# Norm roots on ScalarE, half the first norm on GpSimd, and a first projection that holds the tokens

### What does this kernel compute?

```python
h = layernorm(x)                                   # (x - mean) / sqrt(var + 1e-5)
xp = einsum('bld,ed->ble', h, x_proj_w)            # 96 rows: 64 rank, 16 B, 16 C
delta = softplus(xp[..., :64] @ dt_proj_w.T + dt_proj_b)
# scan over tokens, for each feature d and state n:
#   s = exp(delta * -exp(A_log)) * s + delta * B * h ;  y = sum_n s * C
x = x + y + h * D
h = layernorm(x)
x_scale = max(amax(|h|), 1e-6) / 127
x = x + (round(h / x_scale) @ weight_q.T) * x_scale * weight_scale + bias
```

### What was edited?

The reciprocal root of both norms is no longer a power on GpSimd but `Ln` and then `Exp` with scale -0.5 on ScalarE; the square root of the largest squares stays a power on GpSimd, over 4 columns in place of 8. A load of the table set that holds both functions is written after the last softplus of a chunk. Of the four row blocks of a chunk ScalarE normalises the first two and GpSimd the last two. The first projection takes blocks of tokens as stationary operand and moves the 96 columns of weights, so its result has tokens on the partitions: it is copied to a new tile XQ, transposed by PE and copied to XP, and B is copied from it before the transpose. The bias rows go straight from DRAM to the output, without the tile `bib`. All places in the queues are new.

```diff
+    NXP = 2
+    NXA = T - NXP
...
             def put_bias(p):
-                if p == 0:
-                    sp.wait_ge(s_w2, 64)
-                sp.dma_start(of[p * L:(p + 1) * L, :].rearrange("(t p) d -> p t d", p=128),
-                             bib[:, :].unsqueeze(1).broadcast_to([128, T, D])).then_inc(s_bi[p % 2], 16)
+                sp.dma_start(of[p * L:(p + 1) * L, :], bias.partition_broadcast(L)).then_inc(s_bi[p % 2], 16)
...
-            def rstd0(p):
-                gp.wait_ge(s_ep, 2 * p + 2)
+            def shift0(p):
+                gp.wait_ge(s_rs, p + 1)
                 if p >= 1:
-                    gp.wait_ge(s_xn, T * p)
-                gp.tensor_tensor(SM[:, 2, :], SM[:, 0, :], halves[:, 0, :], ALU.pow).then_inc(s_rs, 1)
-                gp.wait_ge(s_rs, 2 * p + 1)
-                gp.tensor_tensor(SM[:, 3, :], SM[:, 2, :], SM[:, 1, :], ALU.mult).then_inc(s_rs, 1)
+                    gp.wait_ge(s_xn, NXA * p)
+                gp.tensor_tensor(SM[:, 3, :], SM[:, 2, :], SM[:, 1, :], ALU.mult).then_inc(s_sh, 1)
...
+            def xn_p(p, i):
+                j = NXA + i
+                if i == 0:
+                    gp.wait_ge(s_sh, p + 1)
+                    if p >= 2:
+                        gp.wait_ge(s_tb, 4 * NS * (p - 1))
+                gp.tensor_scalar(XN[p % 2][:, j, :], X[p % NX][:, j, :], SM[:, 2, j:j + 1], SM[:, 3, j:j + 1],
+                                 ALU.mult, ALU.add).then_inc(s_xnp, 1)
...
-                gp.wait_ge(s_pv, p + 1)
-                if p == END:
-                    gp.tensor_tensor(RO[:, 0, :], PW[:, 0, :], halves[:, 0, :], ALU.pow).then_inc(s_pw, 1)
-                    gp.wait_ge(s_am, p + T)
-                    gp.tensor_tensor(RO[:, 1, :], PW[:, 1, :], halves[:, 1, :], ALU.pow).then_inc(s_as, 1)
-                    gp.wait_ge(s_pw, 1)
-                else:
-                    gp.wait_ge(s_am, p + 1)
-                    gp.tensor_tensor(RO[:, :, :], PW[:, :, :], halves[:, :, :], ALU.pow).then_inc(s_as, 1)
+                gp.wait_ge(s_am, p + (T if p == END else 1))
+                gp.tensor_tensor(RO[:, 1, :], PW[:, 1, :], halves[:, :], ALU.pow).then_inc(s_as, 1)
                 gp.wait_ge(s_as, p + 1)
+                gp.wait_ge(s_pv, p + 1)
...
-            def eps0(p):
+            def log0(p):
...
-                act.activation(SM[:, 0, :], MV[:, :, 1], ACT.Copy, bias=1e-5).then_inc(s_ep, 1)
+                act.activation(SM[:, 0, :], MV[:, :, 1], ACT.Ln, bias=eps[:, 0:1]).then_inc(s_ep, 1)
                 act.activation(SM[:, 1, :], MV[:, :, 0], ACT.Copy, scale=-1.0).then_inc(s_ep, 1)
+
+            def rstd0(p):
+                act.wait_ge(s_ep, 2 * p + 2)
                 if p >= 1:
+                    act.wait_ge(s_xn, NXA * p)
+                    act.wait_ge(s_xnp, NXP * p)
+                act.activation(SM[:, 2, :], SM[:, 0, :], ACT.Exp, scale=-0.5).then_inc(s_rs, 1)
...
-                act.activation(PW[:, 0, :], SX[:, 2, :], ACT.Copy, bias=1e-5, scale=1.0 / D ** 3).then_inc(s_pv, 1)
+                act.activation(PW[:, 0, :], SX[:, 2, :], ACT.Ln, bias=eps[:, 0:1], scale=1.0 / D ** 3).then_inc(s_lv, 1)
                 act.activation(SX[:, 1, :], SX[:, 0, :], ACT.Copy, scale=-1.0 / D).then_inc(s_nm, 1)
+                act.wait_ge(s_lv, p + 1)
+                act.activation(RO[:, 0, :], PW[:, 0, :], ACT.Exp, scale=-0.5).then_inc(s_pv, 1)
...
+            def xq_out(p):
+                act.wait_ge(s_xp, p + 1)
+                if p >= 1:
+                    act.wait_ge(s_bct, p)
+                act.activation(XQ[:, :, :], PM[:, :].rearrange("p (t e) -> p t e", t=T)[:, :, 0:96], ACT.Copy).then_inc(s_xq, 1)
...
             def delta(p, g):
...
+                if g == KB - 1:
+                    act.preload_act_table_set("natural_log_exp_and_others")
...
             def x_p(p, g):
...
-                i = pe.matmul(PM[0:96, :], wxs[:, g, :], XT[:, g, :], start=(g == 0), stop=(g == KB - 1))
+                for j in range(T):
+                    i = pe.matmul(PM[:, j * 128:j * 128 + 96], XT[:, g, j * 128:(j + 1) * 128], wxs[:, g, :],
+                                  start=(g == 0 and j == 0), stop=(g == KB - 1), skip_group_check=True)
...
             def b_c(p):
-                pe.wait_ge(s_xpe, p + 1)
+                pe.wait_ge(s_xq, p + 1)
+                pe.wait_ge(s_bce, p + 1)
                 for j in range(T):
-                    i = pe.transpose(PM[:, j * 128:j * 128 + 96], XP[0:96, j * 128:(j + 1) * 128], idf[0:96, 0:96])
+                    i = pe.transpose(PM[0:96, j * 128:(j + 1) * 128], XQ[:, j, :], idf[:, :])
                 i.then_inc(s_bct, 1)
```

More of the change, by code:

```diff
@@ L7 @@
 PLACES = {
[L8 to L52, removed]
[8 rows of a table removed]
[L61 to L68, removed]
+        "act_b": (-130, -118, -100, -69, -69, -64, -38, -23, 108, 130, 167, 170, 171, 178, 182, 183, 208, 224,
@@ new lines @@
+        231, 233, 312, 313, 376, 378, 387, 394, 432, 445, 454, 476, 477, 479, 599, 623, 641, 644, 671, 674,
+        704, 711, 718, 730, 772, 830),
+        "add_c": (2103,),
+        "add_x": (1050,),
+        "aggr0": (-1502,),
+        "amax": (1408,),
+        "ascale": (1323,),
+        "b_c": (-509,),
+        "bc_out": (-503,),
+        "carry": (40, 127, 237, 297, 314, 422, 434, 487, 509, 617, 692, 714, 820, 892, 921, 972),
+        "centre": (1442, 1459, 1569, 1597),
+        "d_t": (-410, -363, -323, -322),
@@ new lines @@
+        "decay": (-86, -86, -85, -84, -70, -23, -6, 13, 19, 25, 82, 86, 97, 118, 119, 132, 145, 174, 189, 216,
+        242, 249, 277, 290, 291, 315, 324, 346, 361, 383, 401, 413, 420, 429, 437, 439, 452, 480, 489, 489,
+        495, 498, 505, 511, 558, 573, 588, 589, 592, 706, 710, 720, 739, 779, 797, 817, 820, 820, 826, 832,
+        853, 895, 896, 902),
+        "delta": (-403, -365, -342, -308),
+        "dl_t": (-308, -210, -157, -136),
+        "du": (-380, -175, -117, -93),
+        "gather": (1126, 1139, 1154, 1182),
@@ new lines @@
+        "idle": (575, 1138, 1368, 1442),
+        "last_q": (-2290, -2224, -2079, -2038),
+        "load": (-2359,),
+        "load_c": (-542, -213, -1, 25),
+        "load_g": (-687, -591, -587, -447, -69),
+        "log0": (-1192,),
+        "put_bias": (-1214,),
+        "q_mm": (2029, 2060, 2071, 2142),
+        "q_t": (1922, 1981, 1994, 2004),
+        "qt_out": (1922, 1931, 1966, 1977),
+        "rstd0": (-1078,),
+        "scale_a": (2054, 2115, 2153, 2175),
+        "scale_out": (646, 689, 727, 783),
@@ new lines @@
+        "scale_p": (1805, 1842, 1961, 1973),
+        "scales": (1483,),
+        "scan": (-23, -22, -22, -22, 8, 55, 58, 84, 118, 120, 143, 166, 184, 196, 207, 211, 221, 224, 226,
+        249, 251, 265, 277, 279, 281, 287, 291, 318, 328, 328, 341, 351, 354, 354, 356, 357, 358, 364, 385,
+        403, 415, 444, 450, 463, 560, 578, 581, 598, 607, 646, 652, 727, 752, 814, 835, 852, 868, 883, 892,
+        936, 939, 939, 947, 948),
+        "shift0": (-1394,),
+        "square": (1417, 1426, 1449, 1487),
@@ new lines @@
+        "stats0": (-1961, -1744, -1651, -1581),
+        "step": (1346,),
+        "store_c": (-876,),
+        "store_g": (-704,),
[8 rows of a table added]
+        "times_c": (-249, -198, 185, 192, 217, 231, 270, 279, 307, 325, 422, 468, 471, 520, 669, 695),
+        "var1": (1563,),
+        "weights": (-1663,),
+        "x_p": (-577, -551, -548, -541),
+        "x_t": (-783, -764, -699, -606),
+        "xn": (-996, -832),
+        "xn_p": (-1073, -1007),
+        "xp_out": (-483,),
+        "xq_out": (-510,),
+        "xt_out": (-701, -660, -611, -570),
@@ L69 @@
 }
 FIRST = {
[L72 to L98, removed]
+        "act_b": (-715, -585, -536, -534, -526, -458, -436, -308, 15, 91, 99, 100),
+        "aggr0": (-2841,),
+        "b_c": (-3749,),
+        "bc_out": (-3904,),
+        "carry": (4, 162),
+        "d_t": (-3017, -2369, -2214, -1914),
+        "decay": (-763, -700, -379, -373, -341, -169, -132, -100, -69, 24, 27, 56),
+        "delta": (-2658, -2354, -2344, -2340),
@@ new lines @@
+        "dl_t": (-1900, -1795, -1685, -1414),
+        "du": (-2251, -1921, -1785, -848),
+        "load": (-3564,),
+        "load_c": (-594, -497, -228, 333),
+        "load_g": (-1671, -581, -581, -527, -458),
+        "log0": (-7184,),
+        "rstd0": (-5814,),
+        "scan": (-304, -270, -270, -250, -187, -168, -46, 118),
+        "shift0": (-7032,),
+        "stats0": (-4591, -4115, -3945, -3914),
+        "store_c": (-2023,),
+        "store_g": (-2724,),
+        "tb": (-1071, -822, -774, -702, -672, -471, -276, -259),
@@ L99 @@
+        "th": (125, 170, 185, 206),
+        "times_c": (-210, -160),
+        "x_p": (-4276, -4213, -4205, -3958),
+        "x_t": (-9035, -8580, -8386, -7097),
+        "xn": (-5662, -5333),
+        "xn_p": (-5679, -5251),
+        "xp_out": (-2705,),
+        "xq_out": (-3064,),
+        "xt_out": (-4674, -4636, -4610, -4563),
 }
 LAST = {
```

(104 more changed lines are left out.)

### What does the profiler show before the change?

How to read it: one execution, slowest core, us unless ns; L and a number is a source line. 1 busy time by engine, 2 the same in 40 slices (tenths; PEclk the granted TensorE clock), 3 DMA queues, 4 the chain that set the end, 5 groups by cost and what they waited for, 6 DMA issues and landing times.

```text
span 2844.3 us, 59792 instructions
## 1 busy us (share of the span) xinstructions
PE 2798.2 (98%) x22838; PEld 2547.4 (90%) x22900; DVE 2723.5 (96%) x2765; ACT 2741.2 (96%) x4990; POOL 2761.5 (97%) x1041
## 2 busy tenths in 40 slices
PE   7999999999999999999999999999999999999997
PEld 6899999899999998998999999999989999999996
DVE  6999999999999999999999999999999999999995
ACT  7999999999999999999999999999999999999993
POOL 4899999999999999999999999999999999999997
PEclk9999999999999999999999999999999999999999
DMA  5235335444344453354443444533534434444334
GB/s 187 94 105 138 80 108 134 113 120 112 94 120 116 112 138 80 108 136 112 120 113 93 121 117 112 138 80 108 135 113 120 113 94 120 117 112 124 80 93 89
DMA packets 198368, 321.23 MB, mean 113 GB/s; under 512 B 93057, under 2 KB 93057, under 8 KB 181698
## 3 DMA queue, kind: packets, MB, share of 16 engines
q1 hardware_dynamic: 164242, 250.29, 28.0%
q0 software_dynamic: 33840, 67.11, 14.5%
HBM read 212.70 MB, written 104.66 MB: 112 GB/s over the span
## 4 chain that ended last, share of the span: by engine, by line
POOL 54%; issue 38%; PE 5%; DMA 1%; ACT 1%; DVE 1%; SPq 0%; POOLq 0%; DVEq 0%; ACTq 0%
POOL A L470 40%; POOL C L487 5%; POOL C L479 4%; POOL RO L442 2%; PE Y L682 1%; PE PB L657 1%; PE PB L660 1%; POOL SM L417 1%; DVE A L810 1%; DMA out<-X 0%; DMA bib<-in_bias 0%; ACT DB L548 0%; PE Y L678 0%; POOL AM L448 0%; ACT A L526 0%
## 5 line engine op out<-in xcount | busy, mean ns | idle before, releaser
L470 POOL TENSOR_TENSOR A<-A,CB 128x2048 f32<-128x2048 f32 x511 | 2367.3, 4843 | 17.6 <-ACT CAR L533 17.6
L810 DVE TENSOR_TENSOR_SCAN A<-A,CAR,PB 128x512 f32<-128x512 f32 x1536 | 1842.1, 1260 | 35.2 <-PE PB L660 15.5
L526 ACT ACTIVATE A<-DEL,an 128x512 f32<-128x512 f32 x2048 | 1350.4, 714 | 0.4
L682 PE MATMUL Y<-idf,A 128*128 128x128 f32 x8192 | 1115.5, 273 | 8.1 <-POOL A L470 5.7
L682 PEld LDWEIGHTS Y<-idf,A 128*128 128x128 f32 x8192 | 937.9, 141 | 54.6 <-issue 33.6
L548 ACT ACTIVATE DB<-XN,BC 128x512 f32<-128x512 f32 x1408 | 958.0, 714 | 2.9 <-DVE XN L840 2.9
L660 PE MATMUL PB<-idf,DB 128*128 128x128 f32 x5632 | 797.1, 273 | 10.0 <-ACT DB L548 6.2
L660 PEld LDWEIGHTS PB<-idf,DB 128*128 128x128 f32 x5632 | 651.1, 141 | 38.9 <-issue 18.5
L657 PEld LDWEIGHTS PB<-DG,XN 128*128 128x128 f32 x5120 | 618.7, 192 | 54.6 <-issue 48.6
L657 PE MATMUL PB<-DG,XN 128*128 128x128 f32 x5120 | 650.6, 275 | 3.4 <-DVE A L810 3.4
L810 DVE TENSOR_TENSOR_SCAN A<-A,PB 128x512 f32<-128x512 f32 x512 | 589.7, 1203 | 29.5 <-PE PB L657 15.4
(11 more groups left out here) (88 smaller groups left out, 1659.3 us busy)
## 6 DMA issues: line engine op xcount, KB each, us to landing
CB<-c_rows SPq DMA_DIRECT2D x128, 1024.0 KB, 5.4
DG<-b_diag SPq DMA_DIRECT2D x160, 256.0 KB, 2.9
out<-bib SPq DMA_DIRECT2D x32, 1024.0 KB, 6.4
out<-X POOLq DMA_DIRECT2D x32, 1024.0 KB, 11.8
X<-in_x SPq DMA_DIRECT2D x31, 1024.0 KB, 7.5
out<-C POOLq DMA_DIRECT2D x31, 1024.0 KB, 9.1
b_diag<-DG SPq DMA_DIRECT2D x2, 1280.0 KB, 11.9
b_diag<-BC SPq DMA_DIRECT2D x160, 2.0 KB, 10.5
```

Source lines behind the costliest of these rows:

```text
L470: gp.tensor_tensor(A[s % NA][:, :, :], A[s % NA][:, :, :], CB[:, s % (4 * NG), :].unsqueeze(1).broadcast_to([128, KB, L]), ALU.mult).then_ ...
L526: act.activation(A[s % NA][:, g, :], DEL[k % 2][:, g, :], ACT.Exp, scale=an[:, g, n:n + 1])\
L682: i = pe.matmul(Y[j][:, g * 128:(g + 1) * 128], A[s % NA][:, g, j * 128:(j + 1) * 128], idf[:, :], is_transpose=True, start=False, stop=(n ...
L810: dve.tensor_tensor_scan(A[s % NA][:, g, :], A[s % NA][:, g, :], PB[(4 * s + g) % NPB][:, :], init, ALU.mult, ALU.add).then_inc(s_scan, 1)
```

### How fast was the old version?

| | |
|---|---|
| time, median of 2 runs | 2843.99 us (2843.92 to 2844.07) |
| the profiled execution | 2846.0 us |
| its span in the trace | 2844.3 us |
| busy: PE, PE weight load | 2798.2 us (98%), 2547.4 us (90%) |
| busy: VectorE, ScalarE, GpSimd | 2723.5 us (96%), 2741.2 us (96%), 2761.5 us (97%) |
| PE clock granted, mean | 0.997 of full |
| chain that ended last | GpSimd 54%, issue 38%, PE 5% |
| HBM traffic | 112 GB/s over the span |

### What was expected?

The prediction took GpSimd to bound the kernel: 75 - 43 - 2 = 30 us more work, about 23 us of idle time, and 10 to 15 us perhaps taken back. It forecast 2857 us, range 2824 to 2890 us.

### Faster or slower?

Run time went up by 1.1%.

| | before | changed | ratio, 95% interval |
|---|---|---|---|
| time | 2844.62 us (2843.92 to 2844.93, 6 runs) | 2877.04 us (2873.76 to 2877.36, 7 runs) | 1.0112 [1.0100, 1.0124] |
| span in the trace | 2844.3 us | 2873.6 us | |

The changed kernel is slower by 32.4 us, or 1.1%. Its page first: busy time (share of the span) of each engine, the shares of the chain that ended last, and the stores of whole chunks (KB each, median us from issue to landing).

The account below looks back on a forecast made before the run.

Parts of the forecast that it names:

- What GpSimd gains or loses comes through almost whole: GpSimd, nearly full and most of the chain of waits: its added or lost work shows almost whole in the time.
- GpSimd's sum, 30 us more: GpSimd over the run: 75 us for normalisations, less 43 and 2 us for the two norms' powers, 30 us more.
- a normalisation at 1176 ns: GpSimd's two normalisations per chunk, priced from the like operation on 128x512: 64 of them add 75 us.
- the power over four columns to cost as much as the one over eight: Second norm on GpSimd: 2052 ns against 2107 ns in the last chunk, so only 2 us saved.
- 43 us off for the first power: GpSimd loses the power of the first norm, 42.7 us in all.
- the 10 to 15 us that I took back: Some of GpSimd's idle time and a shorter first and last chunk may take back 10 to 15 us.
- The projection on PE ends between 101 and 135 us, no change: First projection on PE: from 120 us as 256 pieces to 101 to 135 us as 1024, counted as no change.
- the rival case: PE sets the pace, short pieces stream at 96 columns, reordered queues remove waits: 20 us less, 2824 us; no separate chance given.
- ScalarE loses 23 us, none of it on the path: ScalarE loses 51 us of normalisations, gains a 15 us copy and 13 us of small steps: 23 us less, off the path.
- The bias rows cost nothing: The bias rows are prefetched, so they add no time.

### Why was the prediction right in direction and wrong in its reasons?

The change made the kernel slower by 32.4 us. The main cause is the order of two stores to the output. GpSimd issues both: that of tile X (a chunk's result of the first layer) and that of tile C (the second layer's result of the chunk before). The changed queue issues X just ahead of C. C then lands 13.7 us after its issue and no longer 9.1, and ScalarE waits for it before the squares of the second norm, which write C again. With C issued first and nothing else altered the changed kernel took 2853.6 us and no longer 2877.04. The second cause is the new form of the first projection: with the old form put back as well it took 2845.26 us, and the kernel before 2845.81 us beside it.

I predicted 2857 us, with 2824 to 2890 us as the range and 0.85 for a change within 2%. The time lies in the range, but the slowdown is 32 us where I forecast 13. That the direction came out was luck: neither cause stood in my sum, and the extra work of GpSimd, from which I forecast a slowdown, was not there.

- "What GpSimd gains or loses comes through almost whole": this step failed. GpSimd's busy time fell from 2761.5 to 2756.4 us while the kernel slowed by 32.4 us, and with C issued first it stayed at 2755.3 us while the time fell by 23 us. Moving its half of the first norm to ScalarE (47 us less for GpSimd, 39 us more for ScalarE) left 2877.54 us. A full engine is no proof that it paces: in the kernel before PE was fuller still, 498.6 us of 500 against 496.6. Which of the two sets the pace there isn't shown, as no run changed the work of one of them alone.
- GpSimd's sum, 30 us more, was mis-sized in two terms. I priced a normalisation at 1176 ns, the mean recorded. In the timeline of before two such operations start at 1124.05 us and the next instruction at 1125.54, so that each holds the engine for 0.75 us; 64 of them are 48 us and not 75. And I took the power over four columns to cost as much as the one over eight, from a single record of 2052 ns in the last chunk; yet there the first of two such powers starts at 2821.68 us and the second at 2822.69. The timelines show 2.05 us from its start to the next instruction before (1115.86 to 1117.91) and 1.11 us after (1229.37 to 1230.48), 29 us less over 31 chunks. With 43 us off for the first power the sum is 48 - 43 - 29 = -24 us, a relief. The recorded busy time fell by only 5 us; the likely reason is that recorded times can run past the next start and over idle time.
- The number of columns alone doesn't set the price of that power. With C issued first and nothing else altered the same power over four columns took 1.83 us up to the next instruction (1220.33 to 1222.16), and the sum is then 48 - 43 - 7 = -2 us. What sets it stays open. In neither kernel does the sum give a slowdown. The two lines of that trace:

```profile
1220.33 1.76 POOL L452 TENSOR_TENSOR RO<-PW,halves 128x4 f32<-128x4 f32 x1
1222.16 0.20 POOL L455 TENSOR_TENSOR AM<-RO 128x4 f32<-128x4 f32 x1
```

- The sum was also added up wrongly: 30 us less the 10 to 15 us that I took back are 15 to 20 us, or 2859 to 2864 us and not 2857, and an idle time of 3.4 us in 500 is 19 us over the run and not 23.
- The Trainium skill, "Perfetto Trace Analysis", section "GPSIMD Engine Instruction", says to time GpSimd instructions "by the start-to-start spacing of consecutive instructions". This trace bears it out: the same operation is recorded with a mean of 1176 ns before and 778 ns after, while two of them hold the engine for 1.49 us before and 1.48 us after (1241.23 to 1242.71 us).
- "The projection on PE ends between 101 and 135 us, no change": the size was right (130.1 us, from 120.3), the verdict wrong. On an engine that idles 1.4 us in 500, 10 us more, and 3 us more for the transposes behind it (19.2 against 15.9 us), are not nothing. Measured by putting the old form back, the new one costs 8.3 us with C issued first (9.5 us against the kernel before beside each) and 14.9 us with X first, where the projection stands on the chain right behind the squares. The traces don't say where on PE these go: the old form was recorded at 120.3 to 129.9 us and the new one at 127.2 to 130.1 us, depending on the kernel. I had allowed for this engine as the pace only in the rival case, as a gain of 20 us, should the short pieces stream at 96 columns. They don't: with C issued first they took 47.8 us per 384 pieces, 124 ns each, and pieces of 128 columns 50.7 us per 384, 132 ns.
- The Trainium skill, "TensorE: Matmul & The Clock Gate", section "LDWEIGHTS (loading the stationary operand)", says that the time of a weight load goes by its stationary columns, and its formula gives an estimate of 107 ns for 128. The trace is near it: 121.7 us of weight loads for 1024 pieces, 119 ns each (one record is 192 ns long, and neighbours overlap). Four times as many loads of full width, each beside a shorter stream, fit the 124 ns; that the loads set it is an inference, as no run varied them alone.
- "ScalarE loses 23 us, none of it on the path": its busy time fell by 15 us, as the small steps took 19 us and not 13; the copy took 15.7 us, as estimated. Nothing of the relief was seen in the time. But ScalarE came onto the path, by its wait of 35.2 us for the store of C. I had put nothing in the sum for when that store lands, though the places of both stores stand in the lists of the two kernels.
- "The bias rows cost nothing": borne out within the sum of the rest. They land in 12.4 us and no longer 6.4, and HBM reads grew from 212.70 to 245.99 MB; yet with C issued first C lands in 9.2 us, and with the old projection as well the time is that of before.

### What carries over to other kernels?

When a schedule is reordered, list for every reused buffer the transfer that frees it, what is issued just ahead of that transfer, and how long after its issue the next writer comes: in the kernel before 11.7 us of distance held a landing of 9.1 us and not one of 13.7. There the order of the two stores alone cost 78 us (2922.74 us). Issue the store whose buffer is wanted first, first. With several engines full, price each by start-to-start spacing, and don't put work added to any of them down as nothing. Work moved from one full engine to another can take the place of a wait: with the whole first norm on ScalarE its wait for C was all but gone, and the time was the same.

### What did the runs show of the hardware?

Two accumulating stores of 1 MB each from GpSimd, issued 0.9 us apart, land in 9.0 to 9.3 us (the first) and 13.5 to 13.7 us (the second), whichever of C and X is first, in all six kernels that issue them so (medians; C with C first: 9.2 and 9.0 us; C with X first: 13.7, 13.7, 13.6 and 13.5 us). With the other store 31 us away, as in the kernel before, C took 9.1 us. The second thus doesn't take twice as long, but about 4.5 us more. The store ahead isn't all that counts, though: X, 31 us behind C in the kernel before, took 11.8 us. From 1115 to 1140 us, around one such store, a load of 1 MB and small scattered stores of another queue were under way too; no run varied them.

The Trainium skill, "DMA: Bandwidth & Descriptors", section "Two DMAs through the same engine are not ordered", says that descriptors of one queue on one DMA engine start in order but are pipelined. The trace agrees in so far as the first store is not slowed by the second.

A power on GpSimd over 128x4 is recorded at 1.04 us (median) in the changed kernel, 1.75 us with C issued first, and 2.08 us in its one call at the end; over 128x8 at 2.13 us in the kernel before and 1.67 us with X issued first there.

Moving a stall doesn't cost the same everywhere: 35 us of ScalarE waits cost 23 us in the changed kernel, 32 us cost 18 us with the old projection, and 83 us cost 78 us in the kernel before.
